# A graph network and a selective scan on one core: the places of all events in a step order are dealt out again, and the opening gets places and banks of its own

### What is the reference?

```
x = x + gnn(layernorm(x))                 # x: (64, 128, 256)
x = x + ffn(layernorm(x))

def gnn(h):                               # T = 3 rounds, adj used for both directions
    for _ in range(3):
        a = einsum('nm,bmd->bnd', adj, h)
        av = concatenate([a, a], -1)
        z = sigmoid(av @ w3.T + h @ u3.T + b)
        r = sigmoid(av @ w4.T + h @ u3.T + b)
        hv = tanh(av @ w5.T + (r * h) @ u5.T + b)
        h = (1 - z) * h + z * hv
    return h

def ffn(x):                               # fc1 (256 -> 512), mamba (1024 channels, 16 states), fc2 (512 -> 256)
    u, z = split((x @ fc1.T + bfc1) @ W_in.T)
    u = silu(causal_conv4(u) + conv_b)
    dt, B, C = split(u @ W_xproj.T)
    delta = softplus(dt @ W_dt.T + b_dt)
    # scan over the 128 positions of each of the 64 events:
    #   s = exp(delta * A) * s + (delta * u) * B ;  y = sum over the 16 states of s * C
    y = (y + u * D) * silu(z)
    return (y @ W_out.T) @ fc2.T + bfc2
```

### What does the change do?

Every place of the steady tables is dealt out once more, and so is the list `SUM_NEXT` of steps whose sums TensorE takes one step later. The first two groups get tables of their own (`FIRST`, `SECOND`), looked up by group through `places(g)`. The fusing of the weights gets places in half steps too, counted through the first two bodies (64 and up lie in the second) (`PE_WIN`, `PE_CU`, `PE_WF` and their counterparts), and it goes through the banks of `dA`, which hold nothing before the first scan: three in turn for the pieces, the fourth for the bias row, where before two banks of `pb` and `yp` served. The bias row is computed first and not last, and the pieces of `wf` have a semaphore of their own. No operation on a group's data is added or left out. In the diff the lookups `t.pe_a` and the like, which stand where `PE_A` and the like stood, are cut, and so are the same loops over half steps on the other engines.

```diff
-ACT_SQUARES = 3
-ACT_NORM = 7
-PE_T0 = 8
-ACT_T0 = 10
-PE_A = (11, 27, 44)
-ACT_A = (11, 28, 43)
-PE_ZG = (13, 28, 45)
-ACT_ZG = (13, 32, 47)
-PE_R = (18, 32, 49)
-ACT_R = (17, 33, 49)
-DVE_R = (17, 34, 51)
-PE_HV = (19, 35, 54)
-ACT_HV = (20, 38, 54)
-DVE_DIFF = (20, 38, 54)
-DVE_GATED = (21, 38, 54)
-DVE_H = (23, 40, 54)
-PE_T = (25, 41, 57)
-ACT_T = (25, 42)
-ACT_X1 = 57
-POOL_RSTD = (4, 57)
-ACT_NORM2 = 59
-PE_TURN2 = 61
-ACT_TURN2 = 63
-PE_U = (0, 4, 18, 25)
-ACT_U = (2, 7, 17, 26)
-PE_TAPS = (1, 10, 20, 27)
-ACT_UT = (3, 12, 24, 31)
-DVE_U = (4, 14, 23, 31)
-PE_X = 34
-ACT_X = 36
-PE_DT = (36, 39, 43, 44)
-ACT_DT = (40, 41, 42, 47)
-ACT_EXP = (42, 45, 47, 49)
-ACT_LN = 51
-POOL_DELTA = (52, 53, 55, 56)
-POOL_DU = (53, 55, 56, 58)
-DVE_CAP = (54, 61)
-PE_Z = (50, 56, 60, 61)
-ACT_ZT = (52, 56, 62, 63)
-DVE_Z = (52, 56, 61, 62)
-PE_OUT = (6, 7, 9, 11, 13, 16, 17, 19)
-ACT_ADD = 22
-DVE_Y = (24, 41, 51, 69)
-SUM_NEXT = (0, 2, 4, 7, 8, 9, 11, 13, 14, 15, 16, 17, 19, 21, 22, 27, 28, 30)
+STEADY = Places(
+    act_squares=4,
+    act_norm=6,
+    pe_t0=8,
+    act_t0=11,
+    pe_a=(10, 28, 44),
+    act_a=(12, 29, 44),
+    pe_zg=(11, 30, 47),
+    act_zg=(16, 32, 49),
+    pe_r=(21, 31, 52),
+    act_r=(20, 34, 51),
+    dve_r=(20, 34, 51),
+    pe_hv=(22, 38, 53),
+    act_hv=(24, 40, 53),
+    dve_diff=(24, 40, 54),
+    dve_gated=(24, 40, 54),
+    dve_h=(24, 40, 54),
+    pe_t=(26, 41, 60),
+    act_t=(27, 42),
+    act_x1=58,
+    pool_rstd=(3, 58),
+    act_norm2=61,
+    pe_turn2=63,
+    act_turn2=63,
+    pe_u=(2, 7, 21, 27),
+    act_u=(2, 7, 21, 28),
+    pe_taps=(5, 8, 22, 29),
+    act_ut=(4, 11, 25, 31),
+    dve_u=(4, 14, 25, 31),
+    pe_x=31,
+    act_x=36,
+    pe_dt=(36, 40, 44, 48),
+    act_dt=(39, 41, 44, 47),
+    act_exp=(45, 47, 48, 50),
+    act_ln=51,
+    pool_delta=(52, 53, 54, 55),
+    pool_du=(53, 56, 57, 59),
+    dve_cap=(54, 61),
+    pe_z=(49, 54, 57, 61),
+    act_zt=(51, 54, 60, 62),
+    dve_z=(53, 58, 61, 62),
+    pe_out=(7, 7, 9, 11, 15, 15, 19, 19),
+    act_add=24,
+    dve_y=(30, 50, 51, 69))
+FIRST = STEADY._replace(
+    act_squares=0,
+    act_norm=0,
+    pe_t0=0,
+    act_t0=9,
+    pe_a=(0, 16, 39),
+    act_a=(13, 32, 43),
+    pe_zg=(0, 30, 40),
+    act_zg=(14, 32, 47),
+    pe_r=(2, 30, 44),
+    act_r=(21, 35, 47),
+    dve_r=(2, 16, 43),
+    pe_hv=(5, 32, 49),
+    act_hv=(23, 36, 53),
+    dve_diff=(7, 19, 55),
+    dve_gated=(9, 19, 59),
+    dve_h=(9, 34, 60),
+    pe_t=(13, 38, 52),
+    act_t=(29, 37),
+    act_x1=59,
+    pool_rstd=(14, 50),
+    act_norm2=59,
+    pe_turn2=63,
+    act_turn2=61,
+    pe_u=(0, 12, 23, 28),
+    act_u=(4, 8, 25, 32),
+    pe_taps=(0, 16, 26, 30),
+    act_ut=(6, 14, 27, 33),
+    dve_u=(0, 6, 17, 21),
+    pe_x=34,
+    act_x=34,
+    pe_dt=(35, 38, 41, 45),
+    act_dt=(35, 41, 43, 47),
+    act_exp=(43, 45, 46, 50),
+    act_ln=52,
+    pool_delta=(11, 27, 34, 44),
+    pool_du=(22, 30, 44, 48),
+    dve_cap=(32, 45),
+    pe_z=(50, 55, 57, 59),
+    act_zt=(52, 55, 57, 60),
+    dve_z=(25, 44, 52, 58))
+SECOND = STEADY._replace(
+    act_squares=3,
+    act_norm=5,
+    pe_t0=9,
+    act_t0=5,
+    pe_a=(10, 28, 44),
+    act_a=(8, 30, 45),
+    pe_zg=(15, 29, 49),
+    act_zg=(10, 33, 48),
+    pe_r=(19, 31, 50),
+    act_r=(15, 34, 52),
+    dve_r=(12, 22, 25),
+    pe_hv=(25, 35, 51),
+    act_hv=(26, 38, 54),
+    dve_diff=(12, 22, 25),
+    dve_gated=(16, 23, 28),
+    dve_h=(17, 24, 34),
+    pe_t=(27, 39, 56),
+    act_t=(29, 40),
+    act_x1=57,
+    pool_rstd=(4, 56),
+    act_norm2=60,
+    pe_turn2=62,
+    act_turn2=62,
+    pe_u=(2, 7, 18, 24),
+    act_u=(1, 8, 19, 25),
+    pe_taps=(6, 9, 19, 25),
+    act_ut=(4, 11, 21, 29),
+    dve_u=(5, 13, 21, 31),
+    pe_x=32,
+    act_x=37,
+    pe_dt=(38, 39, 42, 46),
+    act_dt=(39, 41, 44, 48),
+    act_exp=(40, 44, 47, 49),
+    act_ln=52,
+    pool_delta=(51, 52, 54, 56),
+    pool_du=(51, 56, 57, 58),
+    dve_cap=(56, 61),
+    pe_z=(49, 53, 55, 60),
+    act_zt=(51, 54, 56, 58),
+    dve_z=(52, 54, 55, 62))
+def places(g):
+    return (FIRST, SECOND)[g.n] if g.n < 2 else STEADY
+PE_WIN = (8, 27, 31, 37, 39, 44, 50, 53)
+ACT_WIN = (24, 33, 43, 45, 50, 57, 59, 64)
+PE_CU = 2
+ACT_CU = 57
+DVE_CU = 60
+PE_WF = (55, 63, 101, 103)
+ACT_WF = (65, 76, 109, 118)
+ACT_CB = (30, 43)
+DVE_CB = (11, 39)
+DVE_DIAG = (3, 4, 12, 13, 14, 16, 40, 54)
+SUM_NEXT = (0, 2, 7, 8, 9, 11, 12, 16, 17, 19, 20, 21, 22, 23, 25, 27, 28, 29, 30)
...
-        AT_WIN = [at[k] // 2 for k in range(ROUNDS)
-                  for at in (PE_A, PE_ZG, PE_R, PE_HV, PE_T)][3:3 + N_WIN] + [PE_HV[2] // 2]
-        AT_WF = [18 + i for i in range(N_WF)]
-        AT_SPLIT = (1, 2)
-        AT_DIAG = 2
-        def win_bank(use):
-            bank = pb[:, :, :] if use % 2 == 0 else yp[:, 0, :, :]
-            return bank.rearrange("p a w -> p (a w)")
+        scan_banks = dA[:, :, :, :].rearrange("p a r w -> p (a r w)").rearrange("p (k n) -> p k n", k=4)
+        cu_bank = scan_banks[:, 3, :]
+        def fuse_bank(use):
+            return scan_banks[:, use % 3, :]
         def wf_bank(use):
-            return yp[:, use % 2, :, :]
+            return fuse_bank(N_WIN + use).rearrange("p (a w) -> p a w", a=2)
...
-                wait(pe, s_kept, use - 1)
-                o = win_bank(use)
-                if use < N_WIN:
-                    f, n = divmod(use, 2 * DI // 512)
-                    for k in range(M4):
-                        last = mm(o, fc1_raw[:, k, f * P:(f + 1) * P], win_raw[k][:, n * 512:(n + 1) * 512],
-                                  start=(k == 0), stop=(k == M4 - 1))
-                else:
-                    for k in range(M4):
-                        for n in range(N_CU):
-                            last = mm(o[term(n), :], col("bfc1", k), win_raw[k][:, n * 512:(n + 1) * 512],
-                                      start=(k == 0), stop=(k == M4 - 1), skip_group_check=True)
+                wait(pe, s_kept, use - 2)
+                f, n = divmod(use, 2 * DI // 512)
+                for k in range(M4):
+                    last = mm(fuse_bank(use), fc1_raw[:, k, f * P:(f + 1) * P], win_raw[k][:, n * 512:(n + 1) * 512],
+                              start=(k == 0), stop=(k == M4 - 1))
                 last.then_inc(s_fused, 1)
+            def fused_cu():
+                pe.wait_ge(s_raw, N_RAW)
+                for k in range(M4):
+                    for n in range(N_CU):
+                        last = mm(cu_bank[term(n), :], col("bfc1", k), win_raw[k][:, n * 512:(n + 1) * 512],
+                                  start=(k == 0), stop=(k == M4 - 1), skip_group_check=True)
+                last.then_inc(s_cu, 1)
...
-                wait(pe, s_kept, N_WIN + use - 1)
+                pe.wait_ge(s_kept, N_WIN + use - 2)
...
+            def fuse(h):
+                if h in PE_WIN:
+                    fused_win(PE_WIN.index(h))
+                if h == PE_CU:
+                    fused_cu()
+                if h in PE_WF:
+                    fused_wf(PE_WF.index(h))
+            def body(gn, pr, sc, tl, opening=None):
                 for n in range(STEPS):
-                    half_step(gn, pr, tl, 2 * n)
-                    sums(sc, tl, n)
-                    for use, at in enumerate(AT_WIN):
-                        if fuse == "win" and n == at:
-                            fused_win(use)
-                    for use, at in enumerate(AT_WF):
-                        if fuse == "wf" and n == at:
-                            fused_wf(use)
-                    half_step(gn, pr, tl, 2 * n + 1)
+                    for half in range(2):
+                        half_step(gn, pr, tl, 2 * n + half)
+                        if opening is not None:
+                            fuse(2 * STEPS * opening + 2 * n + half)
+                        if half == 0:
+                            sums(sc, tl, n)
```

More of the change, by code:

```diff
@@ L2 @@
 from contextlib import ExitStack
+from typing import NamedTuple
 import concourse.bass as bass
@@ L75 @@
-PE_TAPS = (1, 10, 20, 27)
-ACT_UT = (3, 12, 24, 31)
-DVE_U = (4, 14, 23, 31)
-PE_X = 34
-ACT_X = 36
-PE_DT = (36, 39, 43, 44)
-ACT_DT = (40, 41, 42, 47)
-ACT_EXP = (42, 45, 47, 49)
-ACT_LN = 51
-POOL_DELTA = (52, 53, 55, 56)
-POOL_DU = (53, 55, 56, 58)
-DVE_CAP = (54, 61)
-PE_Z = (50, 56, 60, 61)
-ACT_ZT = (52, 56, 62, 63)
-DVE_Z = (52, 56, 61, 62)
-PE_OUT = (6, 7, 9, 11, 13, 16, 17, 19)
-ACT_ADD = 22
-DVE_Y = (24, 41, 51, 69)
-SUM_NEXT = (0, 2, 4, 7, 8, 9, 11, 13, 14, 15, 16, 17, 19, 21, 22, 27, 28, 30)
+class Places(NamedTuple):
+    act_squares: int
+    act_norm: int
+    pe_t0: int
+    act_t0: int
+    pe_a: tuple
+    act_a: tuple
+    pe_zg: tuple
+    act_zg: tuple
+    pe_r: tuple
+    act_r: tuple
+    dve_r: tuple
+    pe_hv: tuple
+    act_hv: tuple
+    dve_diff: tuple
+    dve_gated: tuple
+    dve_h: tuple
+    pe_t: tuple
+    act_t: tuple
+    act_x1: int
+    pool_rstd: tuple
+    act_norm2: int
+    pe_turn2: int
+    act_turn2: int
+    pe_u: tuple
```

(136 more changed lines are left out.)

147 lines of the change are left out of this document (78 added, 69 removed).

### What does the profiler show before the change?

The page is one execution under the profiler, slowest core; times in us unless marked ns, Lnnn a source line. Parts: engine busy times, 40 slices in busy tenths (PEclk is TensorE's granted clock), DMA queues, the critical chain, the costliest instruction groups (busy, mean ns, idle before and its releaser), DMA issues.

```text
span 3950.6 us, 60223 instructions
## 1 busy us (share of the span) xinstructions
PE 3469.3 (88%) x21344; PEld 2430.4 (62%) x21344; DVE 3536.1 (90%) x2565; ACT 2864.7 (73%) x6883; POOL 3633.2 (92%) x1739
## 2 busy tenths in 40 slices
PE   6888888998888999888999988899988889988864
PEld 4666666666666666666666666666666666666532
DVE  2179999999999999999999999999999999999997
ACT  2377777777778777777777777877777777777764
POOL 0089999999999999999999999999999999999997
PEclk9999999999999999999999999999999999999976
DMA  3044444343444344444434444434444443444441
GB/s 107 14 113 104 100 116 111 96 116 97 113 110 116 88 109 116 104 103 113 114 92 117 102 107 110 116 93 104 115 105 106 110 114 97 110 103 106 113 115 51
DMA packets 404303, 409.32 MB, mean 104 GB/s; under 512 B 42238, under 2 KB 390655, under 8 KB 403489
## 3 DMA queue, kind: packets, MB, share of 16 engines
q1 hardware_dynamic: 404000, 405.48, 40.6%
HBM read 320.38 MB, written 76.55 MB: 100 GB/s over the span
## 4 chain that ended last, share of the span: by engine, by line
PE 42%; DVE 19%; POOL 19%; issue 10%; ACT 9%; DMA 1%; SPq 0%; DVEq 0%; POOLq 0%; ACTq 0%
POOL dbu L1123 12%; PE gb L511 12%; DVE dA L1046 9%; PE pb L606 6%; PE yp L683 6%; PE yp L669 5%; POOL hs L1143 4%; DVE hs L1046 4%; PE pb L579 4%; DVE hc L1056 3%; ACT dA L899 3%; PE pb L629 2%; POOL delta L1129 1%; PE gb L536 1%; POOL du L1134 1%
## 5 line engine op out<-in xcount | busy, mean ns | idle before, releaser
L1123 POOL TENSOR_TENSOR dbu<-du,bc 128x1024 f32<-128x1024 f32 x1024 | 2409.5, 2375 | 96.2 <-DVE hs L1046 65.4
L899 ACT ACTIVATE dA<-d,par 128x256 f32<-128x256 f32 x4096 | 1704.0, 466 | 252.2 <-DVE hc L1056 210.4
L1046 DVE TENSOR_TENSOR_SCAN dA<-dA,dbu 128x1024 f32<-128x1024 f32 x640 | 1464.7, 2289 | 102.1 <-ACT dA L899 94.6
L1143 POOL TENSOR_TENSOR hs<-hs,bc 128x1024 f32<-128x1024 f32 x384 | 911.4, 2373 | 4.6 <-DVE hs L1046 4.6
L1046 DVE TENSOR_TENSOR_SCAN hs<-dA,dbu 128x1024 f32<-128x1024 f32 x384 | 872.0, 2278 | 5.5 <-POOL dbu L1123 2.3
L1056 DVE TENSOR_TENSOR hc<-dA,bc 128x1024 f32<-128x1024 f32 x640 | 780.8, 1220 | 38.3 <-PE yp L669 24.8
L606 PE MATMUL pb<-u_sb,cw 128*128 128x256 f32 (+3 forms) x2048 | 477.6, 379 | 35.9 <-ACT u_sb L850 35.9
L579 PE MATMUL pb<-xnT,win 128*128 128x256 f32 x1536 | 398.1, 389 | 75.0 <-DVE u L1022 44.0
L606 PEld LDWEIGHTS pb<-u_sb,cw 128*128 128x128 f32 x2048 | 373.0, 190 | 117.9 <-ACT u_sb L850 49.6
L669 PE MATMUL yp<-hc,ksum 128*32 128x256 f32 x5120 | 409.1, 398 | 12.9 <-DVE hc L1056 12.7
L579 PEld LDWEIGHTS pb<-xnT,win 128*128 128x128 f32 x1536 | 270.6, 193 | 154.3 <-DVE u L1022 59.4
(11 more groups left out here) (147 smaller groups left out, 4719.0 us busy)
## 6 DMA issues: line engine op xcount, KB each, us to landing
du<-du_rows SPq DMA_DIRECT2D x1024, 128.0 KB, 3.2
d<-d_rows SPq DMA_DIRECT2D x1024, 128.0 KB, 2.8
bc<-bc_rows SPq DMA_DIRECT2D x256, 128.0 KB, 3.0
d_rows<-delta SPq DMA_DIRECT2D x32, 768.0 KB, 3.8
du_rows<-du SPq DMA_DIRECT2D x32, 768.0 KB, 6.6
xin<-in_x SPq DMA_DIRECT2D x32, 256.0 KB, 7.1
x1b<-x SPq DMA_DIRECT2D x32, 256.0 KB, 2.3
du_rows<-du SPq DMA_DIRECT2D x32, 256.0 KB, 2.1
```

Of the source, the lines that this page charges most:

```text
L899: last = fn(dA[:, n % 2, r, :], d4[:, qt % 2, c % CQ * R + r, :], ACT.Exp, scale=col("alog", n * R + r))
L1046: nc.vector.tensor_tensor_scan(dst, a, dbu[:, dbu_slot(g, n), :, :].rearrange("p s w -> p (s w)"), 0.0, ALU.mult, ALU.add).then_inc(scanne ...
L1123: tt(dbu[:, dbu_slot(g, n), :, :], du4[:, qt % 2, c % CQ * R:c % CQ * R + R, :], bc[:, g.par, 0, q, :].unsqueeze(1).to_broadcast([P, R, W] ...
L1143: tt(h, h, bc[:, g.par, 1, q, :].unsqueeze(1).to_broadcast([P, R, W]), ALU.mult).then_inc(hs_done, 1)
```

### How fast was the old version?

| | before |
|---|---|
| time, median of 3 runs | 3954.48 us (3952.43 to 3955.88) |
| the profiled execution's own time | 3952.7 us |
| its span | 3950.6 us |
| GpSimd busy | 3633.2 us (92%) |
| VectorE busy | 3536.1 us (90%) |
| TensorE busy | 3469.3 us (88%) |
| ScalarE busy | 2864.7 us (73%) |

### What was predicted before the run?

The prediction took GpSimd to bound the kernel once the scan runs. From 3954.5 us it took 11 us for the opening and 14 us for GpSimd's idle time, giving 3929.5 us; it predicted 3930 us, range 3888 to 3966.

### Faster or slower?

Run time went down by 2.2%.

| | before | after |
|---|---|---|
| time, median | 3955.18 us (4 runs) | 3867.31 us (3865.53 to 3870.56, 4 runs) |
| after as a share of before | | 0.978, 95% interval 0.9763 to 0.9796 |
| span of the profiled execution | 3950.6 us | 3868.5 us |
| start of the first scan, by the trace | 223.5 us | 199.7 us |
| start of the third group's scans | 452.7 us | 435.4 us |

The kernel became 88 us faster, 2.2%. A group has 32 scans, so every 32nd scan in the trace starts a group, and the last four rows split the difference of the two spans, 82.1 us: 17.3 us up to the third group, 65.2 us in the 29 groups from there to the last (116.4 us a group before, 114.1 after), and 0.4 us given back at the end.

A forecast was written before the change was run, and what follows sets the result against it.

The forecast's parts named there:

- the bound: Once the scan runs, GpSimd bounds the kernel: busy 487.58 of 500 us, its products alone setting the pace.
- the ceiling: Steady groups: a better order can win at most GpSimd's idle time before its dbu products, 88.3 us over 3,400 us.
- only a small part, about 14 us: Steady groups: share of GpSimd's 88.3 us idle time expected to go, about 14 us, sign not sure.
- three pieces of about 3.6 us: Opening, TensorE's chain before the first scan: two window fusings and one wf fusing come off it, some 11 us.
- The way to the other side: Later gating and sums make VectorE wait for TensorE, 1 us in each of 32 groups: about 3975 us; slower, chance 0.20.

### Why was the prediction wrong in size?

The prediction was right in direction (faster, 3930 us) and too small: the time was 3867.3 us, below its range of 3888 to 3966 us.

**The main cause.** The gain is GpSimd's idle time in the steady groups. GpSimd sets the pace, and before the change it stood idle 3.14 us in each group, after 1.03 us; its busy time stayed (113.4 and 113.2 us). The period, from one group's scans to the next's, fell from 116.59 to 114.26 us, and from the third group to the last that is 65.2 of the 82.1 us between the two profiled spans. With only the opening changed the kernel took 3927.5 us at the old period of 116.56 us, with only the steady places changed 3907.9 us at 114.21 us.

The idle time that went had two parts (in return the waits for a DMA rose from 0.44 to 1.02 us a group). One, 1.18 us a group, stood before GpSimd's product 11 (products and scans of a group are counted from 0): it waited for the scan of step 8. VectorE was late with that scan because ScalarE's decays for steps 5 and 7 were late (0.98 and 1.69 us a group) and, by 0.84 us, because of a sum of TensorE. ScalarE, in order, had first waited 1.63 us for the reciprocal root of the first normalisation and then 3.95 us for the graph network's first product with adj, which TensorE reached only after 6.0 us of work from the turning of the normalised rows on (4.9 after the change). With only the chain from the first normalisation to the first gates at its old places in the changed kernel, VectorE's waits before these scans came back (1.35 and 1.07 us a group), GpSimd's before product 11 too (2.23 us), and the kernel took 3965.1 us, 98 us more. That is over the 65.2 us that the steady groups had gained, so it is not the old loss alone: the old chain also fits badly among the new places.

The other part, 1.36 us a group before products 16 and 17, is not this chain's: it did not come back when the chain was put back, and it stayed when the chain alone was moved. These products wait for scans 13 and 14. In every kernel with the first round from the r gate on at its old places VectorE took 22.6 us from the end of scan 8 to the end of scan 14 (idle 2.2 to 2.5 us, of which 1.1 to 1.7 ahead of the r gate), and with those places new 20.1 to 20.7 us (idle 0.2 to 0.8). That points to the r gate and what follows it in that round, but no run moved these places alone, so this half is argued and not shown.

The Trainium skill, in "PSUM — Partial Sum Buffer", section "Engine vs sequencer instructions", says that the queues of ScalarE, VectorE and GpSimd are strictly first in, first out. The trace agrees: in one group ScalarE stood idle 4.14 us for a matmul, with a decay behind it whose buffer came free 1.5 us after the wait began.

**What was right: the bound and the ceiling.** The prediction took GpSimd as the engine that sets the pace and its 88.3 us of idle time as the most that a better order can win in the middle. Both held: 58.4 of the 88.3 us went (29.9 left), and GpSimd is now busy 495 of 500 us.

**The step that failed: "only a small part, about 14 us".** For the steady groups the prediction took 14 of the 88.3 us of idle time; measured were 65.2 us. It was argued from the size of the moves, one to four half steps and often on all engines together. But the size of a move tells nothing of its worth; what counts is which work lies behind which wait. The chain just named is eight numbers, six of them moved by one half step; putting it back cost 98 us. Moved alone, with all other steady places as before, it cost 109 us (4036.8 against 3927.5 us), since the product with adj then stood ahead of a convolution that had not moved away. The ceiling, 3 us of idle time a group, was a better guide: most of it (70.5 of the 88.3 us) was waits for VectorE, at the same three products in every group, and a new order took nearly all of that away.

**The opening: the right pieces, but less than half of the gain.** The prediction took three pieces of about 3.6 us, 11 us in all, off the chain of work that the first scan waits for: two window fusings and one `wf` fusing, which fill TensorE's wait for the second normalisation. They do. Before and after:

```profile
115.49 1.12 PE L519 MATMUL gb<-ident,h_tok 128*128 128x128 f32 x4 [11.46 <-ACT h_tok L786]
```

```profile
103.75 0.66 PE L665 MATMUL gb<-ident,h_tok 128*128 128x128 f32 x4 [2.50 <-ACT h_tok L945]
```

The chain holds six window fusings where it held eight (6.9 us less) and three pieces of `wf` where it held four (12.4 us and not 14.2, as the first now takes 5.30 us). That is 8.7 us, near the 11. But the first scan came 23.8 us earlier, and the other 15.1 us the prediction did not look for: 4.0 us since the split of a bias no longer stands between ScalarE's moments and the first normalisation; 0.9 us more up to the second normalisation; 8.4 us from there to the first logarithm, where TensorE stood idle 8.7 us before and stands 4.3 us now; 1.8 us behind that. The bias row is computed first but still on the chain, and so is its split (90.5 to 98.8 us after, 102.8 to 110.5 before). The 4.0 us are seen in ScalarE's stream ahead of the first normalisation. Before:

```profile
20.45 0.61 ACT L750 ACTIVATE cub<-hs 1x512 bf16<-1x512 f32 x1
...
25.25 0.63 ACT L754 ACTIVATE u<-u_sb 1x512 bf16<-1x512 f32 x1
25.79 0.46 ACT L782 ACTIVATE nmr<-neg,rstd 128x1 f32<-128x1 f32 x2
```

and after:

```profile
20.73 0.19 ACT L935 ACTIVATE neg<-total 128x2 f32<-128x2 f32 x1
21.80 0.48 ACT L941 ACTIVATE nmr<-neg,rstd 128x1 f32<-128x1 f32 x2 [0.88 <-POOL rstd L1288]
```

Between the moments and the normalisation (`nmr`) ScalarE split two halves of the convolution's bias, 20.45 to 25.88 us; now it waits 0.88 us for the root alone. Of the 23.8 us, 7.5 were lost again where the second group meets the new steady places (119.7 us from its predecessor, 112.2 before). The new banks alone bring next to nothing: with the old order of the opening in the new banks the first scan stood at 222.2 us, before at 223.5. Whether the new order needs them was not tried.

**The way to the other side.** The prediction feared that the later gating and sums would make VectorE wait for TensorE by 1 us a group. That wait rose, from 20.7 to 34.1 us in 2,900 us, or 0.5 us a group, and was paid for by the waits that went. Alone, with the other steady places as before, the new output places and sums do more than was feared: that wait rose to 41.9 us, 0.9 us a group more, and the kernel took 4014.7 us against 3927.5.

**What stays open.** The first two thirds of the steady places, moved for all stages together, gave 1.4 of the 2.3 us a group (3890 us), the last third the rest. Which single place in the first two thirds does most was not found; it is not ScalarE's first gates, whose old place cost nothing in the changed kernel (3866.3 us). Nor is it shown what took away the waits before products 16 and 17.

### What carries over to other kernels?

Where several in-order engines share a loop, the idle time of the engine that sets the pace, per round and with its releaser, is the price list: look at which step it stands before, and follow it back to the event that an engine waited for with other work behind it. Check at which step each wait of that way lies; one with a fitting name may belong to another part of the loop. Do not judge a new order by how far the events moved, and do not try it in parts by stage: a part of a good order was 60 to 110 us slower here than the kernel before (4014.7 to 4064.5 us, with the new opening), while a cut by time, all stages together, kept most of the gain. Where an old and a new order meet, count the meeting: it cost 7.5 us in the change and 22.6 us where only the steady places were new.
